# Gram triangles on one core: ScalarE packs nine rows, transposes in four row tiles

## The chip, the cores and the metric

The kernel runs on one core of a Trainium2 chip. The metric is the device time of one execution in microseconds (us). Three runs of the kernel before gave 252.46, 252.48 and 252.58 us; the median is 252.48 us.

## The reference

For 2048 batches of 64 feature vectors with 128 elements each, all in float32, the kernel computes the matrix of inner products and returns its part above the diagonal, 2016 numbers a batch:

```python
r_x = 0.00021031 + 1.00007 * normal((2048, 64, 128), float32)
_IU, _JU = np.triu_indices(64, k=1)
gram = jnp.einsum('bfd,bgd->bfg', x, x)
return gram[:, _IU, _JU]
```

64 MiB are read and 15.75 MiB written.

## The kernel before

The work is cut into 128 **units** of 16 batches. A unit is one load of 512 KB into one of eight slots of `x_sb`: partition p holds eight features of one batch, each with its 128 elements. Two units make a **step** of TensorE (`STEP`), four units a **group** (32 batches, `GU`), eight units a **store** (two groups, `SG`), sixteen units a turn of the loops of ScalarE, VectorE and SyncE; TensorE's loop has eight units a turn. Every order is written out by hand, one program for each engine, tied by semaphores:

- **SyncE** (L147 to L155) issues the load of unit k once unit k - 8 is transposed (`transposed`), and at the end the last stores.
- **TensorE** (L170 to L210). A step is `transpose_unit` for units k0 and k0+1, then `gram_unit` for units k0-2 and k0-1. `transpose_unit` (L174) has 16 transposes: for each of the eight features of a partition, one of partitions 0 to 63 and one of 64 to 127. Each loads 64 rows x 128 columns of `x_sb` as weights and streams 64 columns of the identity. The two halves go to two different banks of PSUM: `xt_ps` has four slots of one bank each (`TS`), a half takes one. Unit k0 may be transposed as soon as unit k0-2 was moved, unit k0+1 as soon as unit k0-1 was (`moved`). `gram_unit` (L186) has 16 float32 matmuls of 128 x 64 by 128 x 64, into one of four banks of `gram_ps`, in two column tiles (partitions 0 to 63 and 64 to 127 of the output); the profile has two records for each of them, 32 a unit.
- **ScalarE** (L212 to L227) moves `xt_ps` to `xt_sb`, one half unit (512 columns) a copy (`move_half`), each as soon as its half is transposed. At the very end it packs the lower rows of the last group.
- **VectorE** copies each unit's grams out (L244), and for each group makes one 32 x 32 block transpose of 2048 columns into `square` (L253, "swap"), which for a new store waits until the store two before it has been packed, since `square` has two slots. At the end it packs the upper rows of the last group.
- **GpSimd** (L131) takes each store from `square` to `upper` and `lower` in 33 copies of two rows each (`pack`, L109, copy at L122; `BOTH` alternates between the upper 32 rows and the lower 32). A copy writes one element too many in its second row, which the next copy of the same half overwrites, so that a copy waits for the one before it in its half. Then it issues the four output DMAs of the store (`store_half`, L101). Before it packs, it waits for `swapped` of both groups and for the DMAs of the store two before.

Of the kernel before, what the change touches and what calls it, by code (L numbers as in the profile page):

```python
def build(nc, x, out):
# [13 lines left out]
    FPP = 8  # L15
    UB = P * FPP // F

    HP = P // 2
    UNITS = B // UB


# [15 lines left out]
    assert BODY % XS == BODY % XTS == PBODY % XS == PBODY % XTS == PBODY % GS == 2 * PBODY % TS == 0  # L37
    assert PBODY % STEP == 0
    assert UNITS == TURNS * BODY == PTURNS * PBODY

# [4 lines left out]

    UPPER = [(0, i, 2) for i in range(0, HF - 2, 2)] + [(0, HF - 2, 1), (0, HF - 1, 1)]
    LOWER = [(1, i, 2) for i in range(0, HF - 2, 2)] + [(1, HF - 2, 1)]
    BOTH = [piece for pair in zip(UPPER, LOWER) for piece in pair] + [UPPER[-1]]  # L50
    NP = len(BOTH)


    x_units = x.rearrange("(u b) (g t) d -> u (b g) (t d)", b=UB, t=FPP)
    out_stores = out.rearrange("(s g b h) n -> s h b g n", g=SG, b=BLK, h=2)

    with ExitStack() as ctx:  # L57
# [24 lines left out]
        evicted = sem("evicted")  # L82
        swapped = sem("swapped")
        packed = sem("packed")
        packed_up = sem("packed_up")
        packed_low = sem("packed_low")
        stored = [sem(f"stored{s}") for s in range(QS)]

        stored_last = sem("stored_last")
# [18 lines left out]
        def pack(eng, copy, done, before, s, g0, g1, pieces, apart):  # L108

            for n, (half, i, count) in enumerate(pieces):  # L110
                rows, j0 = ((upper, 0), (lower, HF))[half]
# [12 lines left out]
        @block.gpsimd  # L124
        def _(pool):
            nc.gpsimd.memset(ident[:, :], 0.0).then_inc(ident_zeroed, 1)  # L126
            pool.wait_ge(ident_zeroed, 1)
            nc.gpsimd.affine_select(out=ident[:, :], in_=ident[:, :], compare_op=ALU.not_equal, fill=1.0,  # L128
                                    base=0, pattern=[[-1, P]], channel_multiplier=1).then_inc(ident_ready, 1)

            pool.wait_ge(padded, 1)  # L131
            for n in range(STORES - 1):
                turn, s = n // QS, n % QS

                pool.wait_ge(swapped, (n + 1) * SG)
# [9 lines left out]
            pack(pool, nc.gpsimd.tensor_copy, packed, (STORES - 1) * NP, QS - 1, 0, SG - 1, BOTH, 2)  # L145

        @block.sync  # L147
        def _(sp):
            def body(turn):
                for k in range(BODY):  # L150
                    if not (known(turn) and k < XS):
                        sp.wait_ge(transposed, 2 * (turn * BODY + k - XS + 1))
# [6 lines left out]
            sp.wait_ge(packed, STORES * NP)  # L159
            for half in range(2):  # L160
                store_half(sp, stored_last, t, s, 0, SG - 1, half)
            sp.wait_ge(packed_low, len(LOWER))
            store_half(sp, stored_last, t, s, SG - 1, SG, 1)
            sp.wait_ge(packed_up, len(UPPER))
            store_half(sp, stored_last, t, s, SG - 1, SG, 0)
            for s in range(QS):
                sp.wait_ge(stored[s], 64 * (TURNS - (s == QS - 1)))
            sp.wait_ge(stored_last, 64 * SG)

        @block.tensor  # L170
        def _(pe):
            def transpose_unit(turn, k):
                pe.wait_ge(loaded[k % XS], 16 * (turn * (PBODY // XS) + k // XS + 1))
                if not (known(turn) and turn * 2 * PBODY + 2 * k < TS):  # L174
                    pe.wait_ge(moved, turn * 2 * PBODY + 2 * k + 2 - TS)
                pe.sem_inc(begun, 1)
                for t in range(FPP):
                    for half in range(2):
                        p0 = half * HP
                        last = nc.tensor.transpose(xt_ps[:, (2 * k + half) % TS, t, :],  # L180
                                                   x_sb[p0:p0 + HP, k % XS, t * D:(t + 1) * D],
                                                   ident[p0:p0 + HP, p0:p0 + HP])
                        if t == FPP - 1:
                            last.then_inc(transposed, 1)

            def gram_unit(turn, k):  # L186
                pe.wait_ge(moved, 2 * (turn * PBODY + k + 1))
                if not (known(turn) and turn * PBODY + k < GS):
                    pe.wait_ge(evicted, turn * PBODY + k - GS + 1)
                for m in range(PAIRS):  # L190
                    for h in range(2):
                        xb = xt_sb[:, k % XTS, (2 * m + h) * F:(2 * m + h + 1) * F]
                        last = nc.tensor.matmul(gram_ps[h * F:(h + 1) * F, k % GS, :, m], xb, xb,  # L193
                                                start=True, stop=True)
                last.then_inc(grams, 1)

            def body(turn):
                for k0 in range(0, PBODY, STEP):
                    for k in range(k0, k0 + STEP):
                        transpose_unit(turn, k)  # L200
# [10 lines left out]

        @block.scalar  # L212
        def _(act):
            def move_half(turn, k, half):
                act.wait_ge(transposed, 2 * (turn * BODY + k) + half + 1)
                if half == 0 and not (known(turn) and turn * BODY + k < XTS):
                    act.wait_ge(grams, turn * BODY + k - XTS + 1)
                dst = xt_sb[:, k % XTS, half * HP * FPP:(half + 1) * HP * FPP].rearrange("d (c t) -> d c t", t=FPP)
                nc.scalar.copy(dst, xt_ps[:, (2 * k + half) % TS, :, :].rearrange("d t c -> d c t")).then_inc(moved, 1)  # L219

            def body(turn):
                for k in range(BODY):
                    for half in range(2):
                        move_half(turn, k, half)

            turns(act, body)


            act.wait_ge(padded, 1)
            act.wait_ge(swapped, GROUPS)  # L230
            act.wait_ge(stored[QS - 1], (TURNS - 1) * 64)
            pack(act, nc.scalar.copy, packed_low, None, QS - 1, SG - 1, SG, LOWER, 1)

        @block.vector
        def _(dve):
# [10 lines left out]
            def swap_group(turn, g):  # L246
# [3 lines left out]
                s, a = g // SG, g % SG  # L250
                if a == 0 and not (known(turn) and turn == 0):
                    dve.wait_ge(packed, (turn * QS + s - QS + 1) * NP)
                nc.vector.transpose(square[:, s, a, 0:HF * F].rearrange("p (j i) -> p j i", j=F),  # L253
                                    gram_sb[:, g % 2, :, :]).then_inc(swapped, 1)

# [12 lines left out]
            pack(dve, nc.vector.tensor_copy, packed_up, None, QS - 1, SG - 1, SG, UPPER, 1)  # L268


_IN = "r_x"
# [17 lines left out]
```

## Time and profile before

| | |
|---|---|
| median of the runs | 252.48 us |
| the profiled execution's own time | 252.72 us |
| its span | 250.9 us |
| busy: TensorE, its weight loads | 207.2 us, 197.2 us |
| busy: GpSimd | 211.6 us |
| busy: VectorE, ScalarE | 162.4 us, 137.0 us |
| read and written in HBM | 67.11 MB, 16.52 MB |

The span is the profile's stretch from the first to the last instruction; what lies around it is 1.8 us. Busy time is the union of an engine's instructions. Matmuls are pipelined, so that TensorE shows as busy when its instructions overlap, and such a row says little on how much is left in it. A start in the timeline is in us from the span's start.

### The profile page before, as it was taken

What the parts mean: (1) busy time and instruction counts of PE and PEld (TensorE: products, weight loads), DVE (VectorE), ACT (ScalarE), POOL (GpSimd) and SP (SyncE); (2) the same over time, 40 slices, a digit from 0 to 9 for tenths busy, and PEclk for the clock granted to TensorE, in tenths of its full rate; (3) what the DMA queues carried; (4) which work ended last, traced back from release to release, by engine and by line L of the source; (5) the groups of instructions that cost most, each with busy time, mean ns of one, the idle gap of its engine ahead of it and who ended that gap; (6) DMA issues with size and microseconds to landing.
All of it is one profiled execution on the core that took longest, in us unless ns stands there. A gap on an engine that the chain in (4) does not pass through costs nothing.

```text
span 250.9 us, 14953 instructions
## 1 busy us (share of the span) xinstructions
PE 207.2 (83%) x6144; PEld 197.2 (79%) x6144; DVE 162.4 (65%) x178; ACT 137.0 (55%) x273; POOL 211.6 (84%) x594
## 2 busy tenths in 40 slices
PE   2896979999999999999999999999899898910000
PEld 2795879999999999999999999999899797900000
DVE  0064767777777777777684958668493929489600
ACT  3563636666666666666666666666646664505000
POOL 1000498999999999999999999999999999999990
PEclk9999999999999999999999999999999999985555
DMA  6999869999999999999999999999999997051335
GB/s 255 415 411 363 289 237 314 363 413 377 413 393 408 386 415 418 393 414 398 415 388 415 393 409 404 415 407 405 407 348 404 368 408 200 3 128 36 81 85 165
DMA packets 22671, 83.80 MB, mean 334 GB/s; under 512 B 3137, under 2 KB 3745, under 8 KB 22657
## 3 DMA queue, kind: packets, MB, share of 16 engines
q1 hardware_dynamic: 18816, 68.15, 69.3%
q0 software_dynamic: 3840, 15.49, 18.9%
q8 instruction: 6, 0.10, 0.1%
q14 instruction: 9, 0.07, 0.1%
HBM read 67.11 MB, written 16.52 MB: 333 GB/s over the span
## 4 chain that ended last, share of the span: by engine, by line
POOL 78%; PE 11%; issue 4%; DMA 3%; DVE 1%; SPq 0%; POOLq 0%
POOL upper L122 45%; POOL lower L122 22%; POOL out L105 11%; PE gram_ps L193 7%; PE xt_ps L180 4%; DMA x_sb<-x 3%; DVE square L253 1%; SPq L153 0%; DVE gram_sb L244 0%; POOLq L57 0%
## 5 line engine op out<-in xcount | busy, mean ns | idle before, releaser
L219 ACT COPY xt_sb<-xt_ps 128x512 f32<-128x512 f32 x256 | 131.8, 599 | 84.1 <-PE xt_ps L180 84.1
L122 POOL COPY upper<-square 128x252 f32<-128x252 f32 (+20 forms) x272 | 133.4, 491 | 27.7 <-DVE square L253 27.7
L193 PE MATMUL gram_ps<-xt_sb 128*64 128x64 f32 x4096 | 134.7, 224 | 5.1 <-DVE gram_sb L244 3.4
L193 PEld LDWEIGHTS gram_ps<-xt_sb 128*64 128x64 f32 x4096 | 125.7, 139 | 9.9 <-DVE gram_sb L244 3.9
L244 DVE COPY gram_sb<-gram_ps 128x512 f32<-128x512 f32 x128 | 82.3, 675 | 44.1 <-PE gram_ps L193 44.1
L253 DVE STREAM_TRANSPOSE square<-gram_sb 128x2048 f32<-128x2048 f32 x32 | 74.0, 2312 | 28.9 <-POOL upper L122 27.6
L180 PE MATMUL xt_ps<-ident,x_sb 64*128 64x64 f32 x2048 | 80.4, 229 | 7.9 <-DMA x_sb<-x 5.6
L180 PEld LDWEIGHTS xt_ps<-ident,x_sb 64*128 64x128 f32 x2048 | 71.5, 142 | 12.9 <-issue 8.5
L122 POOL COPY lower<-square 128x124 f32<-128x124 f32 (+19 forms) x256 | 73.4, 287 | 0.0
L105 POOL DMA_DIRECT2D out<-upper x30 | 16.1, 540 | 4.7 <-POOL upper L122 4.4
L105 POOL DMA_DIRECT2D out<-lower x30 | 16.1, 541 | 0.0
L122 ACT COPY lower<-square 128x62 f32<-128x62 f32 (+15 forms) x16 | 3.9, 247 | 10.4 <-DVE square L253 10.0
L122 DVE COPY upper<-square 128x126 f32<-128x126 f32 (+16 forms) x17 | 8.4, 493 | 0.6
L219 ACT ACT_TABLE_LOAD x1 | 1.3, 1283 | 0.8 <-PEq L282 0.8
L236 DVE MEMSET square<- 128x128 f32 x1 | 0.2, 165 | 0.9 <-PEq L282 0.9
L128 POOL TENSOR_SCALAR_AFFINE_SELECT ident<-ident 128x128 f32<-128x128 f32 x1 | 0.3, 285 | 0.2 <-POOL ident L126 0.2
L126 POOL MEMSET ident<- 128x128 f32 x1 | 0.2, 205 | 0.3 <-POOLq L282 0.3
L282 POOL MEMSET const-float32-0.0<- 128x1 f32 x1 | 0.1, 99 | 0.3 <-issue 0.3
L282 POOL MEMSET const-bfloat16-1.0<- 128x1 bf16 x1 | 0.1, 102 | 0.0
L282 POOL MEMSET const-uint8-127<- 128x1 uint8 x1 | 0.1, 102 | 0.0
L282 POOL MEMSET const-float32-1.0<- 128x1 f32 x1 | 0.1, 99 | 0.0
## 6 DMA issues: line engine op xcount, KB each, us to landing
x_sb<-x SPq DMA_DIRECT2D x128, 512.0 KB, 7.2
out<-upper POOLq DMA_DIRECT2D x30, 380.0 KB, 6.1
out<-lower POOLq DMA_DIRECT2D x30, 124.0 KB, 7.1
out<-upper SPq DMA_DIRECT2D x4, 190.0 KB, 2.4
out<-lower SPq DMA_DIRECT2D x4, 62.0 KB, 1.9
```

What stands on the lines that cost most here:

```text
L105: eng.dma_start(out_stores[turn * QS + s, h, :, g0:g1, cols], rows[q0:q0 + BLK, s, g0:g1, :]).then_inc(done, 16)
L122: copy(dst, src).then_inc(done, 1)
L126: nc.gpsimd.memset(ident[:, :], 0.0).then_inc(ident_zeroed, 1)
L128: nc.gpsimd.affine_select(out=ident[:, :], in_=ident[:, :], compare_op=ALU.not_equal, fill=1.0, base=0, pattern=[[-1, P]], channel_multipl ...
L180: last = nc.tensor.transpose(xt_ps[:, (2 * k + half) % TS, t, :], x_sb[p0:p0 + HP, k % XS, t * D:(t + 1) * D], ident[p0:p0 + HP, p0:p0 + HP])
L193: last = nc.tensor.matmul(gram_ps[h * F:(h + 1) * F, k % GS, :, m], xb, xb, start=True, stop=True)
L219: nc.scalar.copy(dst, xt_ps[:, (2 * k + half) % TS, :, :].rearrange("d t c -> d c t")).then_inc(moved, 1)
L236: nc.vector.memset(square[:, :, :, HF * F:SQ], 0.0).then_inc(padded, 1)
L244: nc.vector.tensor_copy(gram_sb[:, g % 2, :, m:m + PAIRS], gram_ps[:, k % GS, :, :]).then_inc(evicted, 1)
L253: nc.vector.transpose(square[:, s, a, 0:HF * F].rearrange("p (j i) -> p j i", j=F), gram_sb[:, g % 2, :, :]).then_inc(swapped, 1)
L282: nc = bacc.Bacc("TRN2", target_bir_lowering=False, num_devices=1)
```

## The change

1. **Transposes** are of 32 partitions instead of 64: four for each feature (`Q = 4`), each 32 rows x 128 columns of weights and 32 streamed columns, in four row tiles of TensorE. `xt_ps` is laid out by quarter: each quarter has its own bank, and both units of a step share all four banks. `transpose_step` therefore waits until both units of the step before were moved, and `transposed` counts four a unit.
2. **Moves.** `move_unit` moves a whole unit, 1024 columns, in one copy, and waits for the transposes of both units of its step.
3. **Packing.** ScalarE packs the first nine upper rows of each store in five copies (`FIRST`: 252, 244, 236, 228 and 110 elements), after the moves of units 5 and 7 of the next store and of unit 1 of the one after that (`FIRST_AT`). GpSimd packs the rest in 28 copies (`MIXED`) instead of 33; its last four are all of the lower half. GpSimd's stores and VectorE's swap wait for `packed_first` as well. A copy now waits for the one before it in its own half (L127 in the new file).
4. **The end.** For the first group of the last store ScalarE packs the lower rows and the first nine upper ones, GpSimd the other upper ones; for the last group ScalarE still packs the lower and VectorE the upper rows. SyncE stores in another order.

```diff
-    HP = P // 2
+    Q = 4
+    HP = P // Q
...
-    XS, TS, XTS, GS, QS = 8, 4, 4, 4, 2
+    XS, TS, XTS, GS, QS = 8, 2, 4, 4, 2
...
-    STEP = TS // 2
+    STEP = TS
...
+    FIRST = rows_of(0, 0, 9)
+    REST = rows_of(0, 9, HF)
+    MIXED = [piece for pair in zip(REST, LOWER) for piece in pair] + LOWER[len(REST):]
+    NF, NP = len(FIRST), len(MIXED)
+
+    FIRST_AT = {5: (0, 1), 7: (2, 3), 9: (4,)}
...
-        xt_ps = ctx.enter_context(nc.psum_tensor("xt_ps", [P, TS, FPP, HP], fp32))
+        xt_ps = ctx.enter_context(nc.psum_tensor("xt_ps", [P, Q, TS, FPP, HP], fp32))
...
-                if before is not None:
-                    eng.wait_ge(done, before + n - apart + 1)
-                elif n >= apart:
-                    eng.wait_ge(done, n - apart + 1)
+                same = [m for m in range(n) if pieces[m][0] == half]
+                if same:
+
+                    eng.wait_ge(done, before + same[-1] + 1)
...
-                pack(pool, nc.gpsimd.tensor_copy, packed, n * NP if n else None, s, 0, SG, BOTH, 2)
+                pack(pool, nc.gpsimd.tensor_copy, packed, n * NP, s, 0, SG, MIXED)
                 pool.wait_ge(packed, (n + 1) * NP)
+                pool.wait_ge(packed_first, (n + 1) * NF)
...
-            def transpose_unit(turn, k):
-                pe.wait_ge(loaded[k % XS], 16 * (turn * (PBODY // XS) + k // XS + 1))
-                if not (known(turn) and turn * 2 * PBODY + 2 * k < TS):
-                    pe.wait_ge(moved, turn * 2 * PBODY + 2 * k + 2 - TS)
+            def transpose_step(turn, k0):
+                for k in range(k0, k0 + STEP):
+                    pe.wait_ge(loaded[k % XS], 16 * (turn * (PBODY // XS) + k // XS + 1))
+                if not (known(turn) and turn * PBODY + k0 == 0):
+
+                    pe.wait_ge(moved, turn * PBODY + k0)
                 pe.sem_inc(begun, 1)
...
+                for k in range(k0, k0 + STEP):
+                    for t in range(FPP):
+                        for q in range(Q):
+                            p0 = q * HP
+                            last = nc.tensor.transpose(xt_ps[:, q, k % TS, t, :],
+                                                       x_sb[p0:p0 + HP, k % XS, t * D:(t + 1) * D],
+                                                       ident[p0:p0 + HP, p0:p0 + HP])
...
-            def move_half(turn, k, half):
-                act.wait_ge(transposed, 2 * (turn * BODY + k) + half + 1)
-                if half == 0 and not (known(turn) and turn * BODY + k < XTS):
+            def move_unit(turn, k):
+                act.wait_ge(transposed, Q * (turn * BODY + (k // STEP + 1) * STEP))
+                if not (known(turn) and turn * BODY + k < XTS):
                     act.wait_ge(grams, turn * BODY + k - XTS + 1)
...
+            def pack_first(turn, n, g1, only=None):
+
+                if known(turn) and turn * QS + n < 0:
+                    return
+                act.wait_ge(padded, 1)
+                act.wait_ge(swapped, (turn * QS + n) * SG + g1)
+                if not (known(turn) and turn + n // QS == 0):
+                    act.wait_ge(stored[n % QS], 64 * (turn + n // QS))
+                pack(act, nc.scalar.copy, packed_first, (turn * QS + n) * NF, n % QS, 0, g1, FIRST, only)
...
                 for k in range(BODY):
-                    for half in range(2):
-                        move_half(turn, k, half)
...
+                    move_unit(turn, k)
+                    for behind, only in FIRST_AT.items():
+                        if k % SU == behind % SU:
+                            pack_first(turn, k // SU - 1 - behind // SU, SG, only)
...
+            t, s = TURNS - 1, QS - 1
+            pack_first(t, s - 1, SG, FIRST_AT[9])
+            act.wait_ge(swapped, GROUPS - 1)
+            act.wait_ge(stored[s], t * 64)
+            pack(act, nc.scalar.copy, packed_low[0], 0, s, 0, 1, LOWER)
+            pack_first(t, s, 1)
             act.wait_ge(swapped, GROUPS)
-            act.wait_ge(stored[QS - 1], (TURNS - 1) * 64)
-            pack(act, nc.scalar.copy, packed_low, None, QS - 1, SG - 1, SG, LOWER, 1)
+            pack(act, nc.scalar.copy, packed_low[1], 0, s, 1, 2, LOWER)
```

How the change moves the rows is shown at two places. The first is TensorE, one step in the first turn: units 4 and 5 are transposed (L180 before, L198 now), then the grams of units 2 and 3 (L193, L211). Before:

```order
13 L180 MATMUL xt_ps<-ident,x_sb 128x64 [waits loaded4,moved]
14 L180 MATMUL xt_ps<-ident,x_sb 128x64 x15
15 L180 MATMUL xt_ps<-ident,x_sb 128x64 [waits loaded5,moved]
16 L180 MATMUL xt_ps<-ident,x_sb 128x64 x15
17 L193 MATMUL gram_ps<-xt_sb 64x64 [waits moved]
18 L193 MATMUL gram_ps<-xt_sb 64x64 x15
19 L193 MATMUL gram_ps<-xt_sb 64x64 [waits moved]
20 L193 MATMUL gram_ps<-xt_sb 64x64 x15
```

Now:

```order
9 L198 MATMUL xt_ps<-ident,x_sb 128x32 [waits moved,loaded4,loaded5]
10 L198 MATMUL xt_ps<-ident,x_sb 128x32 x63
11 L211 MATMUL gram_ps<-xt_sb 64x64 [waits moved]
12 L211 MATMUL gram_ps<-xt_sb 64x64 x15
13 L211 MATMUL gram_ps<-xt_sb 64x64 [waits moved]
14 L211 MATMUL gram_ps<-xt_sb 64x64 x15
```

(The grams are counted as in the program, 16 a unit, not as in the profile.) 32 transposes with two waits became 64 with one, ahead of all of them.

The second is ScalarE, ahead of its loop. Before, the moves of units 14 and 15 and the branch into the loop:

```order
23 L219 COPY xt_sb<-xt_ps 128x512 [waits grams,transposed]
24 L219 COPY xt_sb<-xt_ps 128x512 [waits transposed]
25 L219 COPY xt_sb<-xt_ps 128x512 [waits grams,transposed]
26 L219 COPY xt_sb<-xt_ps 128x512 [waits transposed]
27 L98 UNCONDITIONAL_BRANCH
```

Now, from the moves of units 4 to 13 (row 3) to those of units 18 to 21 (row 11):

```order
3 L236 COPY xt_sb<-xt_ps 128x1024 [waits grams,transposed] x10
4 L134 COPY upper<-square 128x2x126 [waits swapped,padded]
5 L134 COPY upper<-square 128x2x122 [waits packed_first]
6 L236 COPY xt_sb<-xt_ps 128x1024 [waits grams,transposed] x2
7 L134 COPY upper<-square 128x2x118 [waits packed_first,swapped,padded]
8 L134 COPY upper<-square 128x2x114 [waits packed_first]
9 L236 COPY xt_sb<-xt_ps 128x1024 [waits grams,transposed] x2
10 L134 COPY upper<-square 128x2x55 [waits packed_first,swapped,padded]
11 L236 COPY xt_sb<-xt_ps 128x1024 [waits grams,transposed] x4
```

A move is one row a unit, and copies of `upper` stand between the moves of one step and the next, always behind both moves of a step.

## Rows read from the trace of the kernel before

**Rows 1.** The page's part 2: busy tenths in 40 equal slices of the span.

```profile
PE   2896979999999999999999999999899898910000
...
POOL 1000498999999999999999999999999999999990
```

**Rows 2.** The chain of waits, in order of time: start us, us, what.

```profile
20.47 2.27 issue
...
31.09 1.70 issue
...
124.28 1.42 POOL out L105 x3
...
138.11 1.42 POOL out L105 x3
```

**Rows 3.** The page's groups of instructions: busy, mean ns, idle time before.

```profile
L219 ACT COPY xt_sb<-xt_ps 128x512 f32<-128x512 f32 x256 | 131.8, 599 | 84.1 <-PE xt_ps L180 84.1
...
L244 DVE COPY gram_sb<-gram_ps 128x512 f32<-128x512 f32 x128 | 82.3, 675 | 44.1 <-PE gram_ps L193 44.1
...
L180 PE MATMUL xt_ps<-ident,x_sb 64*128 64x64 f32 x2048 | 80.4, 229 | 7.9 <-DMA x_sb<-x 5.6
L180 PEld LDWEIGHTS xt_ps<-ident,x_sb 64*128 64x128 f32 x2048 | 71.5, 142 | 12.9 <-issue 8.5
```

**Rows 4.** Busy time by stretch: PE, PEld, DVE, ACT, POOL, granted clock, DMA share, GB/s.

```profile
60.00:80.00 20.00, 20.00 (x612) 19.12 (x609) 15.67 (x16) 13.29 (x27) 19.70 (x55) 1.00 1.02 398
```

**Rows 5.** Timeline of TensorE, 119 to 129 us: start, duration, what.

```profile
119.28 1.22 PE L180 MATMUL xt_ps<-ident,x_sb 64*128 64x64 f32 x32
...
122.45 1.22 PE L180 MATMUL xt_ps<-ident,x_sb 64*128 64x64 f32 x32
123.60 2.08 PE L193 MATMUL gram_ps<-xt_sb 128*64 128x64 f32 x64
125.69 1.22 PE L180 MATMUL xt_ps<-ident,x_sb 64*128 64x64 f32 x32
```

**Rows 6.** Timeline of all engines, 195 to 251 us, as far as the end.

```profile
215.12 1.22 PE L180 MATMUL xt_ps<-ident,x_sb 64*128 64x64 f32 x32
...
216.28 3.95 PE L193 MATMUL gram_ps<-xt_sb 128*64 128x64 f32 x128
...
220.78 2.31 DVE L253 STREAM_TRANSPOSE square<-gram_sb 128x2048 f32<-128x2048 f32 x1 [4.38 <-POOL upper L122]
...
225.49 2.31 DVE L253 STREAM_TRANSPOSE square<-gram_sb 128x2048 f32<-128x2048 f32 x1
...
227.88 4.42 ACT L122 COPY lower<-square 128x62 f32<-128x62 f32 x16 [9.96 <-DVE square L253]
227.89 8.93 DVE L122 COPY upper<-square 128x126 f32<-128x126 f32 x17
...
244.53 0.22 POOL L122 COPY upper<-square 128x32 f32<-128x32 f32 x1
...
247.53 0.90 SPq L105 DMA_DIRECT2D out<-upper  x2
```

**Rows 7.** Timeline of ScalarE, 119 to 123.3 us.

```profile
120.03 2.06 ACT L219 COPY xt_sb<-xt_ps 128x512 f32<-128x512 f32 x4 [1.04 <-PE xt_ps L180]
```

**Rows 8.** Groups by shape: line, engine, shape, count | busy, mean ns.

```profile
L122 POOL COPY upper<-square 128x252 f32<-128x252 f32 x15 | 9.7, 644 | 27.7 <-DVE square L253 27.7
...
L122 POOL COPY upper<-square 128x228 f32<-128x228 f32 x15 | 8.9, 590 | 0.0
...
L122 ACT COPY lower<-square 128x62 f32<-128x62 f32 x1 | 0.3, 313 | 10.0 <-DVE square L253 10.0
```

**Rows 9.** The smallest such copy on ScalarE, groups by shape, ScalarE alone.

```profile
L122 ACT COPY lower<-square 128x1 f32<-128x1 f32 x1 | 0.2, 191 | 0.0
```

**Rows 10.** Timeline of TensorE, 6 to 16 us.

```profile
8.98 1.12 PE L180 MATMUL xt_ps<-ident,x_sb 64*128 64x64 f32 x16 [0.16 <-DMA x_sb<-x]
```

**Rows 11.** The page's DMA issues: KB each, median us to landing.

```profile
x_sb<-x SPq DMA_DIRECT2D x128, 512.0 KB, 7.2
```

More of the change, by code:

```diff
@@ L44, in build, with rows_of @@
     SQ = HF * F + HF
[L48 to L51, printed above, removed]
+    def rows_of(half, first, end):
+        return [(half, i, min(2, end - i)) for i in range(first, end, 2)]
+    UPPER = rows_of(0, 0, HF - 2) + [(0, HF - 2, 1), (0, HF - 1, 1)]
+    LOWER = rows_of(1, 0, HF - 2) + [(1, HF - 2, 1)]
+    FIRST = rows_of(0, 0, 9)
[3 more added lines that the diff above has]
+    FIRST_AT = {5: (0, 1), 7: (2, 3), 9: (4,)}
     x_units = x.rearrange("(u b) (g t) d -> u (b g) (t d)", b=UB, t=FPP)
@@ L84, in build @@
         packed = sem("packed")
+        packed_first = sem("packed_first")
         packed_up = sem("packed_up")
-        packed_low = sem("packed_low")
+        packed_low = [sem(f"packed_low{a}") for a in range(SG)]
         stored = [sem(f"stored{s}") for s in range(QS)]
@@ L106, in store_half, with pack @@
                               rows[q0:q0 + BLK, s, g0:g1, :]).then_inc(done, 16)
-        def pack(eng, copy, done, before, s, g0, g1, pieces, apart):
+        def pack(eng, copy, done, before, s, g0, g1, pieces, only=None):
             for n, (half, i, count) in enumerate(pieces):
+                if only is not None and n not in only:
+                    continue
                 rows, j0 = ((upper, 0), (lower, HF))[half]
-                if before is not None:
-                    eng.wait_ge(done, before + n - apart + 1)
-                elif n >= apart:
-                    eng.wait_ge(done, n - apart + 1)
+                same = [m for m in range(n) if pieces[m][0] == half]
+                if same:
+                    eng.wait_ge(done, before + same[-1] + 1)
                 width = F - 1 - j0 - i
@@ L151, in body @@
                     if not (known(turn) and k < XS):
-                        sp.wait_ge(transposed, 2 * (turn * BODY + k - XS + 1))
+                        sp.wait_ge(transposed, Q * (turn * BODY + k - XS + 1))
                     sp.dma_start(x_sb[:, k % XS, :], x_units[turn * BODY + k]).then_inc(loaded[k % XS], 16)
@@ L171, in _ @@
         def _(pe):
-            def transpose_unit(turn, k):
-                pe.wait_ge(loaded[k % XS], 16 * (turn * (PBODY // XS) + k // XS + 1))
-                if not (known(turn) and turn * 2 * PBODY + 2 * k < TS):
-                    pe.wait_ge(moved, turn * 2 * PBODY + 2 * k + 2 - TS)
-                pe.sem_inc(begun, 1)
[L177 to L184, printed above, removed]
+            def transpose_step(turn, k0):
[3 more added lines that the diff above has]
+                    pe.wait_ge(moved, turn * PBODY + k0)
+                pe.sem_inc(begun, 1)
+                for k in range(k0, k0 + STEP):
[5 more added lines that the diff above has]
+                                                       ident[p0:p0 + HP, p0:p0 + HP])
+                            if t == FPP - 1:
+                                last.then_inc(transposed, 1)
             def gram_unit(turn, k):
-                pe.wait_ge(moved, 2 * (turn * PBODY + k + 1))
+                pe.wait_ge(moved, turn * PBODY + k + 1)
                 if not (known(turn) and turn * PBODY + k < GS):
@@ L198, in body @@
                 for k0 in range(0, PBODY, STEP):
-                    for k in range(k0, k0 + STEP):
-                        transpose_unit(turn, k)
+                    transpose_step(turn, k0)
                     if not (known(turn) and turn * PBODY + k0 < STEP):
@@ L213, in _ @@
         def _(act):
-            def move_half(turn, k, half):
-                act.wait_ge(transposed, 2 * (turn * BODY + k) + half + 1)
-                if half == 0 and not (known(turn) and turn * BODY + k < XTS):
+            def move_unit(turn, k):
+                act.wait_ge(transposed, Q * (turn * BODY + (k // STEP + 1) * STEP))
+                if not (known(turn) and turn * BODY + k < XTS):
                     act.wait_ge(grams, turn * BODY + k - XTS + 1)
-                dst = xt_sb[:, k % XTS, half * HP * FPP:(half + 1) * HP * FPP].rearrange("d (c t) -> d c t", t=FPP)
-                nc.scalar.copy(dst, xt_ps[:, (2 * k + half) % TS, :, :].rearrange("d t c -> d c t")).then_inc(moved, 1)
+                dst = xt_sb[:, k % XTS, :].rearrange("d (q c t) -> d q c t", q=Q, t=FPP)
+                nc.scalar.copy(dst, xt_ps[:, :, k % TS, :, :].rearrange("d q t c -> d q c t")).then_inc(moved, 1)
@@ L222, in body @@
                 for k in range(BODY):
-                    for half in range(2):
-                        move_half(turn, k, half)
-            turns(act, body)
-            act.wait_ge(padded, 1)
+                    move_unit(turn, k)
+                    for behind, only in FIRST_AT.items():
+                        if k % SU == behind % SU:
+                            pack_first(turn, k // SU - 1 - behind // SU, SG, only)
+            body(0)
+            body(1)
+            with act.Fori(2, TURNS) as turn:
+                body(turn)
@@ L252, in swap_group @@
                     dve.wait_ge(packed, (turn * QS + s - QS + 1) * NP)
+                    dve.wait_ge(packed_first, (turn * QS + s - QS + 1) * NF)
                 nc.vector.transpose(square[:, s, a, 0:HF * F].rearrange("p (j i) -> p j i", j=F),
@@ L267, in _ @@
             dve.wait_ge(stored[QS - 1], (TURNS - 1) * 64)
-            pack(dve, nc.vector.tensor_copy, packed_up, None, QS - 1, SG - 1, SG, UPPER, 1)
+            pack(dve, nc.vector.tensor_copy, packed_up, 0, QS - 1, SG - 1, SG, UPPER)
 _IN = "r_x"
```

17 lines of the change are left out of this document (10 added, 7 removed).

## The prediction

> **What bounds the kernel now.** First the slices: GpSimd (POOL) and TensorE (PE) are both busy about nine tenths of the middle, but PE ends three slices before GpSimd does [rows 1]. Next the chain of waits, which names who ends last: GpSimd, copy after copy; its period is read from two of its store issues, 138.11 - 124.28 = 13.83 us for eight units [rows 2]. In the groups ScalarE (ACT) sits idle for 84.1 us behind the transposes, and VectorE (DVE) for 44.1 us behind the grams [rows 3]: both have room. The busy times by stretch show that PE had no gap at all from 60 to 80 us [rows 4]. PE by itself takes 3.17 us for a step of two units and 3.24 us where its loop turns, once in four steps: 12.75 us for eight units [rows 5]. So PE runs ahead of GpSimd by 1.08 us a store until the two slots of `square` are full, and then the swap waits for GpSimd (4.38 us at 220.78 [rows 6]) and PE for VectorE. PE ends at 220.23 us, the last swap at 227.80, GpSimd at 244.75, and the last store, issued at 247.53 us, ends the span [rows 6]. About 10 us between the last swap and the end are GpSimd's backlog.
>
> The sum is made against the profiled execution, 252.72 us for a span of 250.9; that is 0.24 us above the median of 252.48 us.
>
> **GpSimd.** The four copies of 252 to 228 elements go; they average some 0.61 us [rows 8], of which about 0.05 us overlaps the next copy. One of the remaining upper copies goes too (12 instead of 13), some 0.35 us. That is 2.6 us less. The last four copies are now all of the lower half and each waits for the one just ahead; I take up to 0.1 us for each, 0.3 us together. 13.83 - 2.3 = **11.5 us** a store: below PE's 12.75 and no bound any more. Its stores now wait for ScalarE's fifth copy, two moves after the store's successor is complete, about when its own copies end.
>
> **The loop of TensorE and ScalarE.** This is the part with a price. Before, each half was moved as soon as it was transposed, and the first transposes of a step needed only the unit two before, so that moves and transposes overlapped. Now ScalarE moves nothing until all 64 transposes of a step are done, and the next transposes wait for both moves. The period of a step is then transposes + handover + two moves + handover:
> - Transposes: 1.22 us from the first start to the last end of a step now, of which 1.15 us hold PE [rows 5]. The new ones are twice as many, half as tall, with half the columns streamed. Today two row tiles work side by side: 32 in 1.15 us are one every 36 ns, while a record is 229 ns long [rows 3], so that many overlap. If four go side by side as two do, the step keeps its 16 rounds and its 1.22 us: I take this, the nearest row. The ends are 0.7 us, if the halved streams set the pace, and 2.2 us, if a transpose costs what it costs now whatever its size.
> - Moves: four halves take 2.06 us, one 0.60, so they start (2.06 - 0.60) / 3 = 0.49 us apart [rows 3, 7]. The smallest copy on ScalarE takes 0.19 us [rows 9]. If that is the fixed part, 512 columns cost 0.41 us, a move of 1024 is 1.01 us, and two, overlapping by 0.11, are 1.91 us. If nothing is saved they stay at 2.06. I take 1.96.
> - Handovers: the swap that ended at 227.80 released ScalarE at 227.88 [rows 6]; I take 0.1 us each.
>
> 1.22 + 0.1 + 1.96 + 0.1 = **3.38 us** a step, 13.5 us for eight units. PE's own work (3.17) and the loop's turn fit inside. The bound moves from GpSimd's 13.83 us to this loop.
>
> **ScalarE's packing** comes behind both moves of a step, when the next transposes run, and has 0.1 + 1.22 + 0.1 = 1.42 us. Two copies of 252 and 244 elements cost 1.36 us if a column costs 2.0 ns, as between the 1 and the 62 columns of [rows 8, 9], and 0.77 us at the moves' 0.8 ns; with 0.1 us between them they just fit. I count nothing; if the window were shorter, they would add what hangs over. They wait for the swap of the store before (done about a step earlier) and for stores issued some ten units before. Behind them the next moves are queued, and PE behind those.
>
> **Other engines.** VectorE has 8 x 0.68 + 2 x 2.31 = 10.1 us of work in 13.5 [rows 3, 6]. A load is issued when its slot's unit is transposed, four steps less the transposes ahead of its use, 12.3 us, and lands in 7.2 [rows 11]. Eight units move 5.23 MB (83.6 MB / 16); at the 398 GB/s of [rows 4], where the DMA share is full, that is 13.1 us, little below 13.5.
>
> **The sum.** Transposes of units 2 and 3 can start when unit 3 is loaded (8.98 us [rows 10]) and both moves of the first step are done (5.67 + 3.38 = 9.05). 62 steps later, at 9.05 + 62 x 3.38 = 218.6 us, those of the last step start; the two early stalls of PE for instructions (2.27 and 1.70 us [rows 2]) add 3.6 us beyond the slack of a step: 222.2. Before it was 215.12, so PE ends **7.1 us later**, at 227.3. Then an eviction, the swap and their handovers, 3.1 us, to 230.4 with no wait for GpSimd. VectorE packs the last upper rows in 8.93 us as now [rows 6]: 239.3. GpSimd's last part and ScalarE's end before. The last store is issued and done 3.4 us + 0.1 later, as from 247.53 to the end now: span 242.8, time **244.6 us**; 7.1 us lost in the stream, 15 us won behind it.
>
> **Rivals.**
> 1. *The transposes grow (slower).* Row tiles beyond two take turns, or a transpose of 32 columns costs no less than one of 64. For it: nothing here shows four at once, and a rate of one every 36 ns could be that of the transposes one by one. Against: at such a rate, with 229 ns for each, nothing in the rows says that a third and a fourth tile must wait. Fully, a step takes 1.0 us more: 62 us, **307 us**. It turns slower than before from 0.13 us a step on.
> The Trainium skill, TensorEngine Tiling (Array Packing), Instruction Overhead, speaks against this change: each matmul has some 60 cycles of overhead, and a tiling factor should not come from a dimension that is already small. At 2.4 GHz that is 25 ns, an estimate of 1.6 us for 64 transposes instead of 1.15, so 28 us more and 272 us.
> 2. *The transposes shrink (much faster).* If the streamed columns set today's 36 ns, they halve, to about 0.7 us a step; the loop would allow 2.9 us. What is shown of the supply with x is today's step of 3.19 us with the DMA share full [rows 4, 5], and I go no lower: 62 x 0.19 = 12 us less, **233 us**. Against it: the weights keep their 128 columns, and their loads are 142 ns long and as many as the matmuls [rows 3].
> The Trainium skill, TensorE: Matmul & The Clock Gate, LDWEIGHTS, says that a load's time goes by its columns, not its rows; by that rule the time stays at 1.15 us and this rival falls.
> 3. *ScalarE's copies do not fit (slower).* They read `square` while GpSimd does, and wait for each other; 0.4 us over the window in half of the steps is 31 x 0.4 = 12 us: **257 us**. It turns slower at 0.25 us over. ScalarE's idle time speaks against a shortage, the single window of 1.42 us for it.
>
> **Chances.** As forecast 0.62, the transposes grow 0.15, shrink 0.13, the copies hang over 0.10. In the forecast's own case the terms give 236 to 256 us: 1.91 or 2.06 us for the moves (-3 or +6 us), handovers off by 0.05 us each (6 us either way), and VectorE's packing quicker once GpSimd is done (-3 us). Most of it lies below 252. The range is 232 to 260 us: it takes in the second and third rivals and leaves the first out. A change of 0.2% is what a measurement of this kernel can tell. Faster: 0.53 + 0.13, less a little, 0.65; same 0.04; slower 0.31.
>
> **What would show it.** Right: GpSimd's period no longer 13.83 us but that of the steps; a step of 3.3 to 3.5 us; PE idle some 0.2 us before each step's transposes, behind ScalarE; moves of about 1.0 us; transposes of a step in 1.2 us; the swap never waiting for `upper`. Wrong: transposes spread over 1.5 us or more, or under 0.9; copies of 252 elements above 0.7 us, or idle time of PE above 0.4 us a step; or GpSimd still ending long after VectorE.

## The result, and the profile after

The changed kernel took 250.14 us (median of five runs, 249.46 to 251.05), against 252.48 us: a ratio of 0.9908, 95% interval 0.9884 to 0.9932. On another chip it gave 250.42 us and 0.9910 (0.9873 to 0.9948). It is faster, by 2.3 us (0.9%) where 7.9 were forecast, inside the range. The profiled execution took 249.46 us with a span of 247.7 us. Medians in this text are over all runs of a kernel, while the ratios leave out those over 1.5% longer than the fastest of the same kernel, which changes the value most for "three turns written out".

The page of the kernel after, the slices and the groups that answer to [rows 1, 3, 8]:

```profile
PE   0696989999999999999999999999999999999600
...
POOL 1000085897969596968969596969779695969970
PEclk9999799999999999999999999999999999999975
...
L236 ACT COPY xt_sb<-xt_ps 128x1024 f32<-128x1024 f32 x128 | 123.3, 1016 | 68.0 <-PE xt_ps L198 68.0
...
L115 POOL DMA_DIRECT2D out<-upper x30 | 16.0, 538 | 31.6 <-ACT upper L134 31.2
```

GpSimd now ends one slice after TensorE instead of three. What it does there is its share of the next-to-last group, until 240.56 us in the timeline. It waits 31.2 us in all for ScalarE's last packing copy ahead of its stores. It no longer lags behind the swaps: its backlog is gone. What took its place stands in the chain of waits of the kernel after, in order of time (start us, us, what), for one step:

```profile
104.48 1.26 PE xt_ps L198 x63
105.84 0.04 ACT xt_sb L236
105.88 0.06 issue
106.06 0.05 issue
106.14 0.60 issue
106.75 1.03 ACT xt_sb L236
107.78 0.14 issue
107.92 1.26 PE xt_ps L198 x64
```

Transposes, first move, second move, transposes again: one closed ring of TensorE and ScalarE, with nobody else in it. (The first move runs from 105.84 us; the pieces called `issue` up to 106.75 lie within it, since the chain follows the second move, which waited for nothing that the profile shows.) The timeline of TensorE in the kernel after shows the same step (start, duration, what, idle time before):

```profile
104.48 1.19 PE L198 MATMUL xt_ps<-ident,x_sb 32*128 32x32 f32 x64 [0.23 <-ACT xt_sb L236]
105.60 2.09 PE L211 MATMUL gram_ps<-xt_sb 128*64 128x64 f32 x64
107.92 1.19 PE L198 MATMUL xt_ps<-ident,x_sb 32*128 32x32 f32 x64 [0.23 <-ACT xt_sb L236]
```

And that of ScalarE in the kernel after:

```profile
104.22 1.33 ACT L134 COPY upper<-square 128x252 f32<-128x252 f32 x2
105.84 1.93 ACT L236 COPY xt_sb<-xt_ps 128x1024 f32<-128x1024 f32 x2 [0.29 <-PE xt_ps L198]
107.65 1.26 ACT L134 COPY upper<-square 128x236 f32<-128x236 f32 x2
```

A step takes 3.44 us (104.48 to 107.92), against 3.17 to 3.24 before [rows 5]. In it TensorE waits 0.23 us for ScalarE, every time. The packing copies lie beside the transposes, and ScalarE still waits 0.29 us for the transposes behind them. The end of the kernel after (answering to [rows 6]):

```profile
228.08 1.19 PE L198 MATMUL xt_ps<-ident,x_sb 32*128 32x32 f32 x64 [0.23 <-ACT xt_sb L236]
...
229.19 3.95 PE L211 MATMUL gram_ps<-xt_sb 128*64 128x64 f32 x128
...
233.92 2.31 DVE L290 STREAM_TRANSPOSE square<-gram_sb 128x2048 f32<-128x2048 f32 x1
...
236.32 5.57 DVE L134 COPY upper<-square 128x126 f32<-128x126 f32 x17
...
239.09 4.38 ACT L134 COPY lower<-square 128x62 f32<-128x62 f32 x16
```

TensorE ends at 233.14 us, 12.9 later than before. From there to the end of the span it is 14.6 us instead of 30.7, so 16.1 are won. The difference, 3.2 us, is that of the spans.

### The profile page after: what moved, and what is told of

It is laid out like the page before. It is cut to its first block, busy times and chain, and to the rows that moved or that the text cites. A ratio compares the mean times of both kernels' runs of the same rounds, so it can differ in the third digit from the quotient of the medians.

```text
span 247.7 us, 18781 instructions
## 1 busy us (share of the span) xinstructions
PE 210.1 (85%) x8192; PEld 200.2 (81%) x8192; DVE 161.7 (65%) x178; ACT 172.6 (70%) x241; POOL 172.3 (70%) x498
## 4 chain that ended last, share of the span: by engine, by line
PE 42%; ACT 31%; issue 21%; ACTq 2%; DMA 2%; SPq 0%
PE xt_ps L198 33%; ACT xt_sb L236 27%; PE gram_ps L211 8%; ACT lower L134 3%; DMA x_sb<-x 2%; ACT upper L134 1%; ACTq L127 1%; ACTq L234 0%; ACTq L245 0%; ACTq L232 0%; ACTq L243 0%; SPq L166 0%
## 5 line engine op out<-in xcount | busy, mean ns | idle before, releaser
L236 ACT COPY xt_sb<-xt_ps 128x1024 f32<-128x1024 f32 x128 | 123.3, 1016 | 68.0 <-PE xt_ps L198 68.0
L211 PE MATMUL gram_ps<-xt_sb 128*64 128x64 f32 x4096 | 135.8, 226 | 0.0
L280 DVE COPY gram_sb<-gram_ps 128x512 f32<-128x512 f32 x128 | 84.7, 679 | 74.9 <-PE gram_ps L211 74.8
L211 PEld LDWEIGHTS gram_ps<-xt_sb 128*64 128x64 f32 x4096 | 127.0, 140 | 2.6
L134 POOL COPY upper<-square 128x216 f32<-128x216 f32 (+5 forms) x192 | 89.0, 464 | 32.0 <-DVE square L290 30.3
L198 PE MATMUL xt_ps<-ident,x_sb 32*128 32x32 f32 x4096 | 78.8, 226 | 23.0 <-ACT xt_sb L236 15.1
L198 PEld LDWEIGHTS xt_ps<-ident,x_sb 32*128 32x128 f32 x4096 | 73.2, 140 | 30.2 <-issue 30.0
L134 POOL COPY lower<-square 128x124 f32<-128x124 f32 (+3 forms) x240 | 69.0, 287 | 3.7
L134 ACT COPY upper<-square 128x252 f32<-128x252 f32 (+6 forms) x80 | 45.5, 569 | 1.2
L115 POOL DMA_DIRECT2D out<-upper x30 | 16.0, 538 | 31.6 <-ACT upper L134 31.2
L134 ACT COPY lower<-square 128x62 f32<-128x62 f32 (+15 forms) x32 | 7.8, 244 | 0.9
L134 DVE COPY upper<-square 128x126 f32<-128x126 f32 (+16 forms) x17 | 5.0, 296 | 0.6
```

The source lines that it names most:

```text
L198: last = nc.tensor.transpose(xt_ps[:, q, k % TS, t, :], x_sb[p0:p0 + HP, k % XS, t * D:(t + 1) * D], ident[p0:p0 + HP, p0:p0 + HP])
L236: nc.scalar.copy(dst, xt_ps[:, :, k % TS, :, :].rearrange("d q t c -> d q c t")).then_inc(moved, 1)
L280: nc.vector.tensor_copy(gram_sb[:, g % 2, :, m:m + PAIRS], gram_ps[:, k % GS, :, :]).then_inc(evicted, 1)
```

## The experiments

The kernel before was run beside each on the same chip (medians 252.04 to 252.83 us). The question: why does a change that wins 16 us behind the matmuls gain only 2?

| kernel | median us | ratio, 95% interval |
|---|---|---|
| packing alone | 233.76 | 0.9251 (0.9222 to 0.9280) |
| two row tiles, unit moves | 233.24 | 0.9228 (0.9194 to 0.9263) |
| transposes and moves alone | 255.67 | 1.0110 (1.0071 to 1.0149) |
| ScalarE written out | 247.08 | 0.9764 (0.9730 to 0.9798) |
| one-column packs | 249.05 | 0.9878 (0.9833 to 0.9923) |
| half of each move | 241.11 | 0.9581 (0.9533 to 0.9628) |
| first loads by unit | 250.37 | 0.9925 (0.9886 to 0.9965) |
| two row tiles, the change's waits | 244.57 | 0.9703 (0.9675 to 0.9732) |
| the change again | 250.42 | 0.9910 (0.9873 to 0.9948) |
| two row tiles, three turns written out | 242.13 | 0.9494 (0.9434 to 0.9554) |

### The packing alone

```diff
-    Q = 4
+    Q = 2
-    XS, TS, XTS, GS, QS = 8, 2, 4, 4, 2
+    XS, TS, XTS, GS, QS = 8, 4, 4, 4, 2
-    STEP = TS
+    STEP = TS // 2
...
```

(with `transpose_unit` and `move_half` as before)

> The packing and the end of the changed kernel, with the transposes (two of 64 partitions) and the half-unit moves of the kernel before. My theory: the packing brings the whole gain by taking GpSimd below TensorE, and the new transposes and moves cost nearly all of it, because they tie TensorE and ScalarE into one loop (3.36 to 3.43 us a step instead of 3.19). Then TensorE here keeps 3.19 us a step and never waits, ends at about 216 us, and with the 14.6 us that the changed kernel has behind the end of its matmuls the span is about 231 us: 230 to 235 us in time. Rival: ScalarE's packing (1.3 us in two of four steps) needs the room that whole-unit moves make, and delays the moves here: then TensorE shows waits for ScalarE, steps of 3.3 us or more, 240 us or more.

233.76 us, as expected, 16 us below the changed kernel. The rival falls: ScalarE's packing needs no larger moves. TensorE has no wait for ScalarE in this trace, and a step is 3.17 us (102.91 to 106.08). The whole gain is the packing's; the other half of the change takes nearly all of it back.

### Two row tiles and whole-unit moves

```diff
+            def transpose_unit(turn, k):
+                pe.wait_ge(loaded[k % XS], 16 * (turn * (PBODY // XS) + k // XS + 1))
+                if not (known(turn) and turn * PBODY + k < STEP):
+                    pe.wait_ge(moved, turn * PBODY + k + 1 - STEP)
...
+                act.wait_ge(transposed, 2 * (turn * BODY + k + 1))
...
+                s0 = 2 * k % TS
+                nc.scalar.copy(dst, xt_ps[:, s0:s0 + 2, :, :].rearrange("d q t c -> d q c t")).then_inc(moved, 1)
```

> As the kernel with the packing alone, but each unit is moved in one copy of 1024 columns (its two halves lie in neighbouring banks), as soon as its own 16 transposes of 64 partitions are done. Theory: what costs in the change is that both units of a step share the four banks, not the size of the move; so this stays at 3.19 us a step, 230 to 235 us, within 1 us of the packing alone. Rival: the later move (a unit at once instead of a half) is itself the cost: steps of 3.3 us or more, and 240 us or more.

233.24 us. This is the fastest kernel of the study, 7.7% below the one before and 6.9% below the changed one by the ratios. The size of the move is no cost: the two kernels lie 0.5 us apart, and their intervals overlap. Its timeline of TensorE, without a wait and at 3.17 us a step:

```profile
102.27 1.22 PE L195 MATMUL xt_ps<-ident,x_sb 64*128 64x64 f32 x32
103.42 2.09 PE L208 MATMUL gram_ps<-xt_sb 128*64 128x64 f32 x64
105.43 1.22 PE L195 MATMUL xt_ps<-ident,x_sb 64*128 64x64 f32 x32
```

### Transposes and moves alone

The changed kernel with GpSimd's 33 copies a store and the end of the kernel before.

> The four row tiles and the whole-unit moves alone; GpSimd packs everything as before. Theory: the loop (3.4 us a step, 13.5 to 13.7 us for eight units) hides behind GpSimd's 13.83 us, so that only the later start counts, about 3 us: 253 to 257 us. Rival: the transposes and moves are no loss, 252.5 us or less.

1.1% slower than before, 255.67 us. GpSimd waits for VectorE only ahead of its first two stores, then packs without a pause; it issues its stores 13.69 us apart (89.94 and 103.63 us), and VectorE's swap never waits for it. TensorE waits 0.23 us for ScalarE in each step all the same: the ring (3.43 us a step, 13.7 for eight units) and GpSimd go at nearly the same pace, so that the ring hides behind GpSimd and what remains is the later start. In this execution, at 259.29 us the longest of six, GpSimd issues its first store at 46.12 us instead of 40.10.

### ScalarE's program written out

```diff
-            body(0)
-            body(1)
-            with act.Fori(2, TURNS) as turn:
-                body(turn)
+            for turn in range(TURNS):
+                body(turn)
```

> The changed kernel with ScalarE's program written out for all turns instead of a loop, so that its waits compare with constants. In the profile after, TensorE's idle time before the transposes of a step grows from 0.16 to 0.23 us, and the step from 3.36 to 3.43 us, at 67 us, where ScalarE enters its loop. Theory: ScalarE's register work for its waits now lies on the path; written out, all steps take 3.36 us, 48 x 0.07 = 3 us less, 246 to 248 us. Rival: the 0.07 us come from elsewhere (GpSimd's copies beside it, the memory), 250 us.

247.08 us. In the changed kernel the timeline of TensorE has its change of pace just where ScalarE enters its loop, behind the transposes at 66.71 us:

```profile
63.35 1.19 PE L198 MATMUL xt_ps<-ident,x_sb 32*128 32x32 f32 x64 [0.16 <-ACT xt_sb L236]
64.47 2.09 PE L211 MATMUL gram_ps<-xt_sb 128*64 128x64 f32 x64
66.71 1.19 PE L198 MATMUL xt_ps<-ident,x_sb 32*128 32x32 f32 x64 [0.16 <-ACT xt_sb L236]
67.83 2.08 PE L211 MATMUL gram_ps<-xt_sb 128*64 128x64 f32 x64
70.14 1.19 PE L198 MATMUL xt_ps<-ident,x_sb 32*128 32x32 f32 x64 [0.23 <-ACT xt_sb L236]
```

With the program written out the same rows keep 0.15 or 0.16 us and 3.36 us, at 100 us and still at 220 (216.88 to 220.24):

```profile
102.66 1.19 PE L198 MATMUL xt_ps<-ident,x_sb 32*128 32x32 f32 x64 [0.15 <-ACT xt_sb L236]
103.78 2.08 PE L211 MATMUL gram_ps<-xt_sb 128*64 128x64 f32 x64
106.02 1.19 PE L198 MATMUL xt_ps<-ident,x_sb 32*128 32x32 f32 x64 [0.16 <-ACT xt_sb L236]
```

So what ScalarE's loop adds to a step is 0.07 us, and it counts, because ScalarE is in the ring. It fits the register work for its waits: in the changed kernel the chain has pieces of ScalarE's sequencer (`ACTq`) ahead of the first move of such a step, and none there in the one written out. The changed kernel:

```profile
105.74 0.02 issue
105.77 0.04 ACTq L234
105.80 0.04 issue
105.84 0.04 ACT xt_sb L236
```

### Packs of one column

```diff
-                              [[QS * SG * SQ, P], [SQ, g1 - g0], [HF + 1, count], [HF, width]])
+                              [[QS * SG * SQ, P], [SQ, g1 - g0], [HF + 1, count], [HF, cut or width]])
                 dst = rows[:, s, g0:g1, at:at + count * width].rearrange("p a (r j) -> p a r j", r=count)
+                dst = dst[:, :, :, :cut or width]
```

(`cut` is 1 for ScalarE's five copies from the third turn on)

> The changed kernel, but from the third turn on ScalarE's five packing copies of a store copy one column of each row and leave the rest of the first nine rows out (with all waits as they are). Theory: these copies lie beside the transposes and cost nothing, so steps stay at 3.43 us and the time at 249.5 to 251 us. Rival (the copies hang over): steps of 3.3 us or less, 244 us or less.

249.05 us, and the step is still 3.43 us, though the two copies that had 252 and 244 elements fell from 1.33 us together to 0.44. The interval includes the changed kernel's ratio. The packing is hidden.

### Half of each move

```diff
+                nq = Q if known(turn) else Q // 2
-                dst = xt_sb[:, k % XTS, :].rearrange("d (q c t) -> d q c t", q=Q, t=FPP)
-                nc.scalar.copy(dst, xt_ps[:, :, k % TS, :, :].rearrange("d q t c -> d q c t")).then_inc(moved, 1)
+                dst = xt_sb[:, k % XTS, :].rearrange("d (q c t) -> d q c t", q=Q, t=FPP)[:, :nq]
+                nc.scalar.copy(dst, xt_ps[:, :nq, k % TS, :, :].rearrange("d q t c -> d q c t")).then_inc(moved, 1)
```

> The changed kernel, but from the third turn on a move copies two of the four quarters of its unit, 512 columns, and leaves the other half of xt_sb as it was. Theory: the moves are on the path between two lots of transposes, so two moves of 1.1 us together instead of 1.93 take the step from 3.43 to what TensorE itself needs, 3.11 + 0.1 = 3.2 us: 48 x 0.23 = 11 us less, 238 to 241 us. Rival (another wait, such as DMA or GpSimd, holds the step): 3.35 us or more, 247 us or more.

241.11 us, some 9 us less: the moves are on the path. The timeline of TensorE in this kernel has steps of 3.25 us and less, with no wait for ScalarE:

```profile
101.34 1.19 PE L198 MATMUL xt_ps<-ident,x_sb 32*128 32x32 f32 x64
102.46 2.09 PE L211 MATMUL gram_ps<-xt_sb 128*64 128x64 f32 x64
104.59 1.19 PE L198 MATMUL xt_ps<-ident,x_sb 32*128 32x32 f32 x64
```

It lies just above what was expected. A new wait shows beside it, 11.0 us in all for loads of x instead of 5.7.

### First loads by unit

```diff
-                for k in range(k0, k0 + STEP):
+                for k in range(k0, k0 + (1 if known(turn) else STEP)):
                     pe.wait_ge(loaded[k % XS], 16 * (turn * (PBODY // XS) + k // XS + 1))
...
+                    if known(turn) and k > k0:
+                        pe.wait_ge(loaded[k % XS], 16 * (turn * (PBODY // XS) + k // XS + 1))
```

> The changed kernel, but in TensorE's first turn (units 0 to 7) unit k0 is transposed as soon as its own load has landed, as in the kernel before. Theory: of the 3 us that the changed kernel is late by its ninth step, the late first transposes (5.73 us instead of 4.27) and the longer time at the lower TensorE clock are a part, so 0.5 to 2 us less: 248 to 249.7 us. Rival: the first moves wait for the second load anyway, nothing gained, 250 us.

250.37 us, no gain that shows. The first transposes start at 4.03 us instead of 5.73 and those of unit 6 at 17.42 instead of 19.13, but those of unit 16 at 41.27 instead of 39.83. The lead is lost in between:

```profile
17.42 0.65 PE L200 MATMUL xt_ps<-ident,x_sb 32*128 32x32 f32 x29
20.72 1.17 PE L200 MATMUL xt_ps<-ident,x_sb 32*128 32x32 f32 x35 [2.65 <-issue]
21.82 3.68 PE L213 MATMUL gram_ps<-xt_sb 128*64 128x64 f32 x64
```

TensorE comes to new instructions earlier and waits 2.65 us for them, until 20.72 us; in the changed kernel it waited 0.43 us, until 20.18. Then its granted clock is 0.50, the lower of its two levels, from 21 to 30 us, and the matmuls take nearly twice as long. So an earlier first load alone buys nothing here.

### Two row tiles with the change's waits

```diff
-                if not (known(turn) and turn * PBODY + k < STEP):
-                    pe.wait_ge(moved, turn * PBODY + k + 1 - STEP)
+                if k % STEP == 0 and not (known(turn) and turn * PBODY + k < STEP):
+                    pe.wait_ge(moved, turn * PBODY + k)
...
-                act.wait_ge(transposed, 2 * (turn * BODY + k + 1))
+                act.wait_ge(transposed, 2 * (turn * BODY + (k // STEP + 1) * STEP))
```

> The kernel with transposes of 64 partitions and whole-unit moves (233.24 us) with nothing but the waits of the changed kernel: transposes of a step wait for both moves of the step before, moves for the transposes of both units of their step. Theory: the waits alone make the loop, and four row tiles cost and bring nothing, so steps of 3.4 us and 247 to 251 us. Rival: the four row tiles are part of the loss (their semaphores, their instructions): then this stays 2 us or more below the changed kernel, 247 us or less.

244.57 us. Two changed waits cost 11.3 us against the kernel of 233.24 us, with no other edit: the ring is shown by itself. But it stays 5 us below the changed kernel (0.9703 against 0.9908), so "four row tiles cost nothing" was wrong, and the rival holds for this part. Its timeline of TensorE:

```profile
101.12 1.22 PE L195 MATMUL xt_ps<-ident,x_sb 64*128 64x64 f32 x32 [0.17 <-ACT xt_sb L235]
102.27 2.09 PE L208 MATMUL gram_ps<-xt_sb 128*64 128x64 f32 x64
104.52 1.22 PE L195 MATMUL xt_ps<-ident,x_sb 64*128 64x64 f32 x32 [0.17 <-ACT xt_sb L235]
```

3.40 us a step, 0.03 less than with four tiles; from unit 16 to the last step that makes 1.5 us. The other 2.8 us are lost before: the transposes of unit 16 begin at 37.00 us here, at 39.83 in the changed kernel and at 36.73 in the one before. Of them 1.25 us are there by the transposes of units 2 and 3 (8.69 against 9.94), since the changed kernel waits for two loads before its first transposes (with loads by unit it is 8.47). Another 1.5 us are two rows of the changed kernel at a lower clock, the grams and the transposes from 25.46 us on (3.09 and 1.65 us, later 2.09 and 1.19).

### Three turns of TensorE written out

```diff
-            body(0)
-            with pe.Fori(1, PTURNS) as turn:
+            for turn in range(3):
+                body(turn)
+            with pe.Fori(3, PTURNS) as turn:
                 body(turn)
```

> The kernel with two row tiles and whole-unit moves (233.24 us), with the first three turns of TensorE written out instead of one: the same work and waits, 1536 more instructions ahead of the loop. The changed kernel has a third more TensorE instructions a turn, and starts the steady part 3 us later. Theory: instructions that are met for the first time are fetched, and stall TensorE by 1.5 to 2.5 us for some of their blocks, after which its clock is lower for a while; so here two or more further stalls, and 3 to 8 us more: 236 to 241 us. Rival: the stalls belong to the first 40 us whatever the program is, 233 to 234 us.

242.13 us; its runs spread from 238.43 to 247.03, and all lie above all of the kernel with one turn written out. By the ratios, (0.9494 - 0.9228) x 252.8 = 6.7 us more than the same work with one turn written out. The page's instruction queue has 12 packets and 0.20 MB instead of 6 and 0.10, and the waits of TensorE in the first 80 us (us in total, times, longest) are mostly for instructions:

```profile
PE gram_ps L208 <- issue: 10.1, 5, 4.5
PE xt_ps L195 <- DMA x_sb<-x: 5.9, 3, 4.0
PE xt_ps L195 <- issue: 2.4, 2, 1.4
```

(This execution took 247.03 us, more than the others, so the sizes of these rows are on the high side.) In the kernel with one turn the same waits are a single one of 2.3 us. Instructions that are met for the first time do stall TensorE. But this does not explain the late start of the changed kernel by longer stalls. It has 128 matmul records a step instead of 96, and 8 such packets instead of 6, yet its waits for instructions in the first 44 us are only 1.9 us in all, where the two-tile kernel with the same waits has 2.5 and the kernel before 4.0. What sets it apart is the granted clock: each of the seven traces with four row tiles has a stretch of some 3 to 10 us at or near 0.50 between 20 and 46 us, while of the two-tile ones with one turn written out the kernel before, the packing alone and the one with the change's waits have none, and the one with unit moves has one. Why is not shown: 2.27 us of waiting in the kernel before left its clock at 1.00, 1.02 us in the changed one came ahead of 0.66.

### The changed kernel again

> The changed kernel itself, once more, beside the next one on the same chip: 249 to 251 us. If the spread of its runs comes from its start, it shows again some 1.5 us between its fastest and slowest, and the start of its seventeenth unit moves with it.

250.42 us, 249.66 to 251.12. The transposes of unit 16 begin at 40.27 us, 0.4 later than in the first profile, and the span is 0.4 us longer. That its spread comes from the start is likely, and not shown by two profiles.

## Why the prediction was wrong, by its steps

- **GpSimd off the path: right.** Its copies of one store run from 100.53 to 109.80 us and their stores take 2.13 us, 11.4 us together (11.5 were forecast), and VectorE's swap waits for it 1.9 us in all, where it waited 27.6 us before, up to 4.5 us at a time.
- **The bound moves to the ring: right**, and so is its form. Four row tiles go side by side: transposes of a step take 1.19 us (forecast 1.22). Two moves take 1.93 us (1.96), a single one 1.016 us (1.01). The rivals that the transposes grow or shrink fall. The Trainium skill, TensorEngine Tiling (Array Packing), Instruction Overhead, puts some 60 cycles on each matmul, for 64 transposes an estimate of 1.6 us at 2.4 GHz. It is 1.12 us from the first of them to the first gram, 17.5 ns each, so the measurement decides against it here. The Trainium skill, TensorE: Matmul & The Clock Gate, LDWEIGHTS, says that a weight load's time goes by its columns and not its rows. The trace agrees: a load of 32 rows has a record of 140 ns, one of 64 rows had 142 [rows 3], and the 16 rounds take 1.12 us, before 1.15.
- **Handovers: a term too small.** 0.2 us a step was taken, from the release of ScalarE by the last swap. From the last end of the transposes to the move it is 105.67 to 105.84, 0.17 us, from the end of the moves (107.77) to the transposes 0.15: 0.32, of which ScalarE's loop makes 0.07. With the 0.06 that transposes and moves were quicker, the step became 3.42 us on average from unit 16 on instead of 3.38: 55 x 0.043 = **2.4 us**.
- **The start: the step that failed most.** The forecast put the transposes of unit 16 at 9.05 + 7 x 3.38 + 3.6 = 36.3 us; they began at 39.83, **3.5 us** late. It took 3.38 us for every step from the first one on. But TensorE's first steps go at little more than half pace. The kernel after:

```profile
5.73 1.92 PE L198 MATMUL xt_ps<-ident,x_sb 32*128 32x32 f32 x64 [5.73 <-DMA x_sb<-x]
9.94 1.92 PE L198 MATMUL xt_ps<-ident,x_sb 32*128 32x32 f32 x64 [2.29 <-ACT xt_sb L236]
11.79 3.68 PE L211 MATMUL gram_ps<-xt_sb 128*64 128x64 f32 x64
15.40 1.41 PE L198 MATMUL xt_ps<-ident,x_sb 32*128 32x32 f32 x64
...
24.72 0.81 PE L198 MATMUL xt_ps<-ident,x_sb 32*128 32x32 f32 x40 [1.02 <-issue]
25.46 3.09 PE L211 MATMUL gram_ps<-xt_sb 128*64 128x64 f32 x64
```

The transposes of a step take 1.92 us and the grams 3.68, later 1.19 and 2.09. So units 2 and 3 are transposed from 9.94 us on instead of 9.05, and the next step comes 5.46 us later instead of 3.38, at 15.40 where 12.4 were forecast: 3.0 of the 3.5 us are lost here. The sign of it was on show: 16 transposes of the kernel before take 1.12 us in [rows 10], against 1.22 for 32 in [rows 5], and its units 4 and 5 are transposed from 12.91 us on, later than was forecast for the slower loop. The durations are those that "first loads by unit" has at a granted clock of 0.50 (3.68 us for grams at 21.82); but from 4 to 16 us the granted clock reads 1.00 in the kernel after, so why the first matmuls are slow stays open.

From 15.40 to 39.83 us it is 24.4 us, where six steps and the 3.6 us for stalls make 23.9. This sum nearly came out, but by luck: "the two early stalls" were carried over from the kernel before, 4.0 us, and the changed kernel waits only 1.9 us for instructions. In their place its clock falls, behind a stall of 1.0 us that ends at 24.72 us:

```profile
25.00:30.00 5.00, 5.00 (x164) 4.84 (x156) 2.06 (x3) 1.93 (x2) 0.00 (x0) 0.66 0.61 220
```

In these columns, those of [rows 4], the granted clock is 0.66 from 25 to 30 us; the kernel before has 1.00 there.

- **ScalarE's packing hides: right**, by 0.29 us beside the two largest copies (1.33 us, forecast up to 1.36 and 0.1 for their wait), and the third rival falls.
- **The end: nearly right.** From the start of the last transposes to the end 20.6 us were forecast and 19.6 measured. VectorE needed 5.57 us instead of 8.93, but the sentence that ScalarE ends before it was wrong: it packs the last lower rows until 243.47 us, VectorE until 241.89.

2.4 + 3.5 - 1.0 = 4.9 us, the difference of the spans (247.7 against 242.8). The median lies 0.7 above the profiled run. So the mechanism held and two terms were too small, the first steps and the handovers. The forecast gain was the difference of 15 us won and 7.1 lost, so that an error of 5 took most of it. What the prediction did not ask is what the new transposes and moves cost against leaving them alone: 16 us, of which the ring makes some 11 and what comes with the four row tiles 5.

## What to carry to other kernels

When a change takes work off the bounding engine and also restructures another pair of engines, cost the two halves apart: here one half was worth 19 us and the other took 16. Buffers that two steps share bank by bank turn an overlap into a ring, in which every handover and every delay on either side counts; write down what each side waits for before and after. And price the first steps by their own rows, not by those of the steady part; instructions added to code that runs once or for the first time are not free there either.

## What was not expected of the hardware

- A transpose of 32 rows by 128 columns of weights costs 17.5 ns in a stream over four row tiles, one of 64 rows 36 ns over two (1.12 us for 64, 1.15 us for 32): the time goes by rounds.
- A copy on ScalarE out of `square`, with elements 128 bytes apart, takes (644 - 191) / 251 = 1.8 ns a column (644 ns for 252 columns in the kernel after, 191 for one in [rows 9]); GpSimd too took 644 ns for 252 [rows 8]. ScalarE's moves out of `xt_ps` take (1016 - 191) / 1023 = 0.8.
- 1536 more weight loads and matmuls met for the first time, at unchanged work, cost 6.7 us.
- The first two lots of transposes and the first grams after TensorE's start take 1.6 to 1.8 times as long as later ones (1.92 against 1.19 us, 3.68 against 2.09), at a granted clock that reads 1.00.
